# Scaled one-hots of every second half-unit written by VectorE instead of GpSimd in the edge loop of a graph block

## The diff under test

For the odd halves (q = 1 and 3) VectorE writes `hot_y[q]`, between the first and the second of its three products. GpSimd writes those of the even halves only. `hot_y_ready` now counts the even halves. TensorE's matmuls of an odd half and SyncE's reload of an odd record go by `products_done`, which VectorE raises after the last product.

```diff
@@ def record_load (SyncE)
-                sp.wait_ge(hot_y_ready, s * 4 + q + 1)
+                if q % 2:
+                    sp.wait_ge(products_done, s * 4 + q + 1)
+                else:
+                    sp.wait_ge(hot_y_ready, s * 2 + q // 2 + 5)
@@ edge loop, GpSimd
-                        pool.wait_ge(hot_low_ready, s * 4 + q + 5)
-                        pool.wait_ge(scatter_done, s * 4 + q + 1)
-                        pool.sem_inc(loop_entered, 1)
-                        nc.gpsimd.tensor_tensor(hot_y[q], hot[q].unsqueeze(2).to_broadcast([P, 2, Y, GRAIN]),
-                                                record[q][:, :, 0:Y].unsqueeze(3).to_broadcast([P, 2, Y, GRAIN]), ALU.mult)\
-                            .then_inc(hot_y_ready, 1)
+                        if q % 2 == 0:
+                            pool.wait_ge(hot_low_ready, s * 4 + q + 5)
+                            pool.wait_ge(scatter_done, s * 4 + q + 1)
+                            pool.sem_inc(loop_entered, 1)
+                            nc.gpsimd.tensor_tensor(hot_y[q], hot[q].unsqueeze(2).to_broadcast([P, 2, Y, GRAIN]),
+                                                    record[q][:, :, 0:Y].unsqueeze(3).to_broadcast([P, 2, Y, GRAIN]), ALU.mult)\
+                                .then_inc(hot_y_ready, 1)
                         pool.wait_ge(record_loaded[ahead], s * 16 + (q + 2) // HALVES * 16)
@@ edge loop, VectorE
-                        dve.wait_ge(hot_y_ready, s * 4 + q + 1)
+                        if q % 2 == 0:
+                            dve.wait_ge(hot_y_ready, s * 2 + q // 2 + 5)
...
                         nc.vector.tensor_tensor(prod[q][:, :, 0:2, :], w[:, :, 0:2, :], s0, ALU.mult)
+                        if q % 2:
+                            dve.wait_ge(hot_low_ready, s * 4 + q + 5)
+                            dve.sem_inc(loop_entered, 1)
+                            nc.vector.tensor_tensor(hot_y[q], hot[q].unsqueeze(2).to_broadcast([P, 2, Y, GRAIN]),
+                                                    record[q][:, :, 0:Y].unsqueeze(3).to_broadcast([P, 2, Y, GRAIN]), ALU.mult)
                         nc.vector.tensor_tensor(prod[q][:, :, 5:8, :], s1, w[:, :, 2:3, :].to_broadcast([P, 2, 3, MUL]), ALU.mult)
@@ edge loop, TensorE
-                        pe.wait_ge(hot_y_ready, s * 4 + q + 5)
+                        if q % 2 == 0:
+                            pe.wait_ge(hot_y_ready, s * 2 + q // 2 + 7)
```

## What the kernel has to compute

```python
s0 = x0[sender]
s1 = x1[sender]
y0 = edge_attrs[:, 0:1]
y1 = edge_attrs[:, 1:4]
p1 = w1 * s0 * y0
p2 = (w2 * s0)[:, :, None] * y1[:, None, :]
p3 = w3[:, :, None] * s1 * y0[:, None, :]
p4 = w4 * jnp.einsum('eum,em->eu', s1, y1) / SQRT3
m0 = jnp.concatenate([p1, p4], axis=-1)
m1 = jnp.concatenate([p2, p3], axis=1)
msg0 = jax.ops.segment_sum(m0, receiver, num_segments=num_nodes)
msg1 = jax.ops.segment_sum(m1, receiver, num_segments=num_nodes)
```

## Baseline

| | before |
|---|---|
| median of three runs | 2256.18 us |
| profiled execution, its own time | 2255.01 us |
| its span in the trace | 2253.5 us |
| PE busy | 2059.6 us (91%) |
| DVE (VectorE) busy | 1316.3 us (58%) |
| ACT (ScalarE) busy | 1047.3 us (46%) |
| POOL (GpSimd) busy | 643.2 us (29%) |
| mean granted TensorE clock | 0.972 of full speed |

### One profiled run, no edit

The page is one execution under the profiler, slowest core; times in us unless marked ns, Lnnn a source line. Parts: engine busy times, 40 slices in busy tenths (PEclk is TensorE's granted clock), DMA queues, the critical chain, the costliest instruction groups (busy, mean ns, idle before and its releaser), DMA issues.

```text
span 2253.5 us, 45132 instructions
## 1 busy us (share of the span) xinstructions
PE 2059.6 (91%) x13564; PEld 1487.5 (66%) x13565; DVE 1316.3 (58%) x2831; ACT 1047.3 (46%) x2326; POOL 643.2 (29%) x759
## 2 busy tenths in 40 slices
PE   7899888888888887799999999999599999989998
PEld 4444344344443437588888888888388888778886
DVE  3212788888888876655555555555612256454444
ACT  6531233333333332277776777767243232464443
POOL 3102677878777774300000000002200000210000
PEclk9999999999999998699999999999899999989999
DMA  6642567767676678345702420042700200220000
GB/s 218 222 164 85 147 191 189 189 185 191 185 191 186 188 206 325 136 183 192 282 19 100 149 105 19 19 168 61 272 24 10 77 27 19 75 75 10 10 10 18
DMA packets 157293, 288.53 MB, mean 128 GB/s; under 512 B 43534, under 2 KB 85271, under 8 KB 152616
## 3 DMA queue, kind: packets, MB, share of 16 engines
q1 hardware_dynamic: 111349, 158.80, 20.6%
q0 software_dynamic: 37552, 121.91, 18.9%
q10 hardware_dynamic: 8322, 6.89, 0.9%
HBM read 233.69 MB, written 53.85 MB: 128 GB/s over the span
## 4 chain that ended last, share of the span: by engine, by line
PE 61%; DVE 11%; issue 9%; DMA 9%; ACT 3%; POOL 3%; DVEq 2%; POOLq 1%; ACTq 0%; SPq 0%
PE psum L2579 14%; DMA big_b<-sender_table,wide 8%; PE psum L2718 6%; PE psum L2751 4%; PE psum L2624 4%; PE psum L2569 4%; PE psum L2570 3%; PE psum L2571 3%; PE psum L2615 3%; PE psum L2655 3%; PE psum L2645 2%; DVE big_b L1745 2%; POOL big_b L1049 2%; DVE big_b L1746 2%; PE psum L2297 2%
## 5 line engine op out<-in xcount | busy, mean ns | idle before, releaser
L1049 POOL DMA_INDIRECT big_b<-sender_table,wide x360 | 368.0, 1022 | 115.0 <-issue 85.7
L2428 PEld LDWEIGHTS psum<-big_b,wide 128*32 128x32 f32 x3600 | 166.3, 109 | 195.2 <-issue 134.4
L2398 PE MATMUL psum<-w_mlp,wide 64*128 64x512 f32 x728 | 207.2, 646 | 78.4 <-DVE big_b L1746 74.9
L2579 PEld LDWEIGHTS psum<-xn_T,big_b 128*128 128x128 f32 x2048 | 261.9, 191 | 21.1 <-issue 3.1
L2428 PE MATMUL psum<-big_b,wide 128*32 128x256 f32 (+2 forms) x3600 | 271.9, 390 | 0.0
L2579 PE MATMUL psum<-xn_T,big_b 128*128 128x128 f32 x2048 | 265.0, 275 | 0.0
L1266 ACT ACTIVATE wide<-psum 128x384 f32<-128x384 f32 x45 | 22.1, 491 | 390.9 <-PE psum L2439 390.9
L1920 DVE TENSOR_TENSOR w_lo<-wide,w_hi 128x512 fp32r<-128x512 f32 x184 | 127.3, 692 | 117.8 <-ACT w_hi L1358 117.8
L2569 PE MATMUL psum<-w_hi,hid_hi 128*128 128x512 f32 x368 | 175.7, 478 | 10.3 <-DVE w_lo L1920 7.2
L1259 ACT ACTIVATE wide<-wide 128x290 bf16<-128x290 f32 x360 | 158.6, 527 | 42.0 <-PEq L2401 37.2
L1744 DVE TENSOR_TENSOR big_b<-psum,big_b 128x512 f32<-128x512 f32 x180 | 124.0, 689 | 83.4 <-DMA big_b<-sender_table,wide 68.2
(11 more groups left out here) (458 smaller groups left out, 3965.5 us busy)
## 6 DMA issues: line engine op xcount, KB each, us to landing
big_a<-in_L_ffn_W SPq DMA_DIRECT2D x12, 2048.0 KB, 14.0
big_b<-in_L_ffn_W SPq DMA_DIRECT2D x12, 2048.0 KB, 13.6
wide<-in_L_ffn_W SPq DMA_DIRECT2D x8, 2048.0 KB, 23.7
wide<-edge_hidden SPq DMA_DIRECT2D x182, 64.0 KB
edge_hidden<-wide SPq DMA_DIRECT2D x21, 512.0 KB, 3.1
tokens_sorted<-zeros SPq DMA_DIRECT2D x29, 256.0 KB, 3.9
adj_dram<-big_a SPq DMA_DIRECT2D x1, 6400.0 KB, 23.6
xn_T<-tokens_sorted POOLq DMA_DIRECT2D x25, 256.0 KB, 2.9
```

The source lines that it names most:

```text
L1049: nc.gpsimd.indirect_dma_start(out=sent[q][:, j, :], out_offset=None, in_=sender_table, in_offset=bass.IndirectOffsetOnAxis(ap=indices[j], ...
L2398: last = nc.tensor.matmul(tile_w[q % 2][:, j, :], h3_slot[q][halves[j], :], w_mlp4[halves[j], :], start=True, stop=True)
L2428: nc.tensor.matmul(msg_psum[k].rearrange("p (c u) -> p c u", u=MUL)[bands[g], cols, :], hot_y[q][:, j, y, :], p[:, of, :], start=False, st ...
L2579: last = nc.tensor.matmul(psum[:, f % UP_BANKS, 0:P], ew1[a][:, c, f * P:f * P + P], tile_T[:, c, :], start=(c == 0), stop=(c == C - 1))
```

## On the chip

Change in run time: -0.28%.

Over 22 runs each the kernel takes 2249.79 us (2244.19 to 2254.62) against 2255.99 us before: a ratio of 0.9972, interval 0.9965 to 0.998, so 6.2 us (0.28%) less. The profiled execution took 2248.25 us, its span is 2246.6 us, at a mean granted clock of 0.972 as before. Of the 6.9 us between the spans of the two traces, 3.7 us lie in the edge loop. Another 3.0 us lie behind it, where the change touches nothing and where the traces of the eight kernels of this document scatter between 1403.5 and 1408.0 us.

The account below looks back on a forecast made before the run. No engine was taken as full in the edge loop; VectorE waited for sender rows behind GpSimd's writes and gathers. Saving 0.32 us in each of 45 passes (14 us) plus 2 us at the turn gave 2240 us, range 2226 to 2252.

Parts of the forecast that it names:

- The wait of the fourth half (0.62 us a pass) goes: Edge loop: VectorE's fourth-half wait for sender rows, 0.62 us a pass, should vanish once GpSimd drops the second half's scaled one-hots.
- The write in the second half is swallowed by the wait of the third: Edge loop: VectorE's added second-half write fits into its third-half wait, which falls from 0.86 to about 0.56 us a pass.
- A write costs VectorE 0.3 us: Edge loop: each of VectorE's two added products of 256 columns a pass was estimated at 0.3 us.
- The pass: 13.19 - 0.62 - 0.30 + 0.60 = 12.87 us: Edge loop: pass time less the two wait reductions plus two writes, 0.32 us less a pass, 14 us over 45.
- GpSimd gets freer at the turn, 2 us more: Turn of a pass in the edge loop: GpSimd being freer there was estimated to save another 2 us.
- Slower if VectorE's own work sets the pace: Edge loop: waits don't shrink, two 0.44 us products a pass add up to 40 us; 2276 us; chance of slower 0.11.

## Review

### Why the prediction was right in its direction and wrong in its size

Forecast: 2240 us, 16 us less, within 2226 to 2252 us, and faster by over 0.3% as the likeliest. Measured: 2249.79 us against 2255.99 us, 6.2 us or 0.28% less. That lies within the range, but just short of the 0.3%, and less than half of the forecast gain came.

**Main cause.** The waits that the change took away came back at another place. By VectorE's busy time and its waits in the second to fourth halves, the loop should have lost 20.9 us; a new wait ahead of the first half, 7.4 to 24.6 us, took 17.2 us of them. This half comes late by a chain across the turn of a pass that does not run through GpSimd's odd writes: last product, TensorE's sum, ScalarE's block flush and node steps, reload of the first record, its landing, two gathers, their landing, first product. From the end of a last product to the first product at the end of the chain it took 14.9 us on average after the change (14.55 us before). That spans the end of one pass and the whole next one, so it ties the time of two passes together. When the change shortened the third and fourth halves, VectorE arrived early and waited, in every second pass. With the sender numbers of the first half loaded apart, so that its gathers no longer need the record, this wait was 2.1 us and the changed kernel took 2239.82 us, 0.9916 of before and 12.6 us less than after the change. The ratios to before and the loops of the traces show what the chain does to the two sides of the change:

| | record chain in place | chain cut (sender numbers of the first half loaded apart) |
|---|---|---|
| GpSimd's odd writes dropped, nobody does them | ratio 0.9963, loop +1.4 us (612.5 to 613.9, in the slowest of five executions) | ratio 0.9865 / 0.9957 = 0.9908, loop -24.8 us (604.6 to 579.8) |
| VectorE's writes added to that | 0.9972 / 0.9963 = 1.0009, loop -5.1 us | 0.9916 / 0.9865 = 1.0052, loop +19.0 us |

With the chain in place, the relief of GpSimd is worth 0.37%, and the load on VectorE costs nothing that is clear of noise. With it cut, the relief is worth 0.92% and the load costs 0.52%. In the traces with the chain cut the relief gives 24.8 us of the loop, where 30 us were forecast: the wait of the fourth half falls by 30.8 us, but that of the third grows by 5.9 us. The load costs 19.0 us of the loop, where 13.5 us were forecast: VectorE's busy time rises by 38.4 us and not by 27 us, and the wait of the third half swallows 19.1 us of it. So the chain is not the whole of the missing gain; the last paragraph of this section says how much is left.

**Point by point.**

- *The wait of the fourth half (0.62 us a pass) goes.* Right: 39.0 to 7.7 us over the loop, 31.3 us, where 28 us were forecast. The closeness is partly luck: of the 39.0 us only 27.4 us were waits for sender rows, and 20.9 us of these went; 11.6 us were waits for TensorE's edge weights, which the prediction did not name, and 11.3 us of these went too.
- *The write in the second half is swallowed by the wait of the third.* Right: that wait fell from 32.0 to 18.3 us, 13.7 us where 0.30 x 45 = 13.5 us were forecast.
- *A write costs VectorE 0.3 us.* Nearly right: 0.33 us from start to start; its busy time in the loop rose by 28.4 us for the 27 us forecast.
- *The pass: 13.19 - 0.62 - 0.30 + 0.60 = 12.87 us.* This step failed. It took all waiting that leaves VectorE as time that leaves the pass, with the ends of the pass joined without a gap. The next first half must be ready 0.3 us sooner too, and its sender rows could not be. The loop lost 3.7 us over 45 passes, 0.08 us a pass instead of 0.32 us.
- *GpSimd gets freer at the turn, 2 us more.* Wrong in sign, and no row stood behind the 2 us: at the turn 17.2 us of wait came up. The whole sum: 28.4 us of work more; 31.3, 13.7 and 4.3 us of wait less in the fourth, third and second halves; 17.2 us more in the first; 3.7 us less in all, as the loop has it.
- *Slower if VectorE's own work sets the pace.* It did not: with nobody writing the odd one-hots and the chain in place, the kernel still took 2249.46 us, 0.9963 of before, against 0.9972 with VectorE's writes.

**What stays open.** Cutting the chain in the kernel before won 9.7 us as well (2247.68 us, 0.9957). So the change by itself, with the chain cut on both sides, gives 0.9916 / 0.9957 = 0.9959, some 9 us, with an uncertainty of about 5 us from the two intervals; in the loops of the traces it gives 5.8 us (604.6 to 598.8), against 3.7 us with the chain. Even at its upper end that is less than the 16 us forecast, and that it is more than the 6.2 us is not clear of noise. So what held back the rest is not shown. In the traces with the chain cut on both sides the waits fell by 44.0 us, a little more than the 41.5 us forecast, but VectorE's busy time rose by 38.2 us instead of 27 us, in part because GpSimd's gathers stretched its short one-hot instructions. Written with two tensor inputs these one-hots weren't stretched; that took 9.3 us of its busy time away and only 2.4 us of the loop, so they aren't the limit by themselves. VectorE is busy for 564.0 of the 598.8 us in that kernel, so little waiting is left for the change to win.

### What to carry to other kernels

A wait that is read from one engine's row is a gain only up to the next chain of nearly the same length. Before summing removed waits, follow each buffer round once: who frees it, who reloads it, who reads it, and over how many passes; here a record of 8 KB, held by the node steps of ScalarE, tied two passes together. Here a pass time that alternated between 12.5 and 14.1 us was the sign of such a ring. And to learn whether an engine's added work matters, leave the work out: if the time stays, look elsewhere. Then cut what you suspect on both sides of the change, not only in the kernel after it: here that showed that the chain explains only a part of the missing gain.

### What the runs showed of the hardware

A record load of 8 KB, issued at 470.24 us while gathers were under way, finished its first lane 1.8 us later and its last 3.8 us later. From issue to the last lane, the load of the first half's record took 2.8 us on average before the change and 3.3 us after it. The Trainium skill, page "DMA: Bandwidth & Descriptors", section "Why a DMA increments its semaphore by 16 and not by 1", says that only the full 16 means that all data has landed. The trace agrees: 14 of the 16 counts were in by 472.75 us, and GpSimd left its wait right after the one at 474.02 us, at 474.05 us.

VectorE's short low one-hot instructions (128 columns, 16 bit, one tensor input and a scalar) were stretched beside GpSimd's gathers. In the changed kernel with the chain cut, 71 of 360 took over 0.35 us, each while a gather was being issued; the 74 that met none took 0.24 us on average. But 286 met one, and it is the moment that decides: all 71 started 0.50 to 0.67 us into a gather's issue and ended 0.99 to 1.04 us into it, about when it ended. The 86 that started in the first 0.45 us of an issue took 0.24 us on average and 0.25 us at most. With two tensor inputs none was stretched by that much (0.47 us at most, 0.42 us on average). The Trainium skill, page "SBUF — State Buffer", section "SBUF: two separate sides", tells of a port pair shared by VectorE and GpSimd that the first comer holds for its whole instruction. That the port is the cause here is not shown. Read so, the trace agrees with the blocking but not with its length: a gather's issue took 1.0 us, no stretched instruction took over 0.50 us, and one that started in the first 0.45 us of an issue ran through unhindered.

The kernel before took 2258.01 us on one chip and 2250.26 us on another, 0.34% apart, which is more than the change brought. Only runs of one chip, or ratios to before on the same chip, could be compared here.
